# Gating layer 0's experts: four pairs on the hidden values and four on the input, or all eight on the input

## What was changed

All eight pairs of layer 0 are gated on the input. The four spreads for pairs of `hidden` and the four multiplications that followed them become two spreads and two multiplications of the input for the other two halves, for each image. No `up` of layer 0 now comes before the gates in the streams' dependencies, and the input buffer for gated `x` has four blocks instead of two. Layer 1 is as it was.

```diff
-ON_HIDDEN = (4, MIXED_PAIRS)
-GATINGS = ((("x", 0), ("h", 0), ("h", 1), ("x", 1), ("h", 2), ("h", 3)),
+ON_HIDDEN = (0, MIXED_PAIRS)
+GATINGS = ((("x", 0), ("x", 1), ("x", 2), ("x", 3)),
            (("x", 0), ("h", 0), ("x", 1), ("h", 1)))
-X_BLOCKS = 2
+X_BLOCKS = 4
```

## What the kernel has to compute

```python
logits = jnp.einsum('bsd,de->bse', x, gate_w) + gate_b
probs = jax.nn.softmax(logits, axis=-1)
top_probs, top_idx = jax.lax.top_k(probs, 2)
top_probs = top_probs / jnp.sum(top_probs, axis=-1, keepdims=True)
dispatch = jnp.sum(jax.nn.one_hot(top_idx, n_experts, dtype=x.dtype) * top_probs[..., None], axis=-2)
h1 = jnp.einsum('bsd,edh->bseh', x, w1)
h2 = jnp.einsum('bsd,edh->bseh', x, w2)
hidden = jax.nn.silu(h1) * h2
expert_out = jnp.einsum('bseh,eho->bseo', hidden, w3)
return jnp.einsum('bseo,bse->bso', expert_out, dispatch)
```

## The kernel as it stood

| | us |
|---|---|
| median of 3 runs (lowest to highest) | 196.41 (196.38 to 196.66) |
| the profiled execution, its time | 198.54 |
| its span on the slowest core, core 1 | 196.6 |
| spans of the 8 cores | 189.1 to 196.6 |
| busy on core 1: PE, DVE, ACT, POOL | 172.9, 117.2, 68.8, 27.7 |

### Its profile

One profiled execution on the slowest core, in us unless ns is written; L12 is line 12 of the kernel. 1 busy time (PEld: TensorE's weight loads), 2 busy tenths in 40 slices (PEclk: granted clock), 3 DMA queues, 4 the chain that ended last, 5 costly groups with the idle time before them and its releaser, 6 DMA issues.

```text
span 196.6 us, 4513 instructions; the slowest of 8 cores (189.1 to 196.6 us)
## 1 busy us (share of the span) xinstructions
PE 172.9 (88%) x1858; PEld 114.5 (58%) x1858; DVE 117.2 (60%) x275; ACT 68.8 (35%) x124; POOL 27.7 (14%) x37
## 2 busy tenths in 40 slices
PE   0999999994869978999399959999999998999991
PEld 0779889863535547444356544257766865666660
DVE  0040099959996962475936763339744969655543
ACT  2250334066222242643102223832442253444430
POOL 8310044141400001200001530000001700000000
PEclk9999999999556997579759985999999999999998
DMA  4999999970000000000000000000000000000000
GB/s 69 258 294 305 330 312 316 314 269 1 2 0 0 3 2 3 0 0 0 0 3 0 5 0 0 3 0 0 3 3 0 3 5 13 3 0 3 3 5 13
DMA packets 5556, 12.52 MB, mean 64 GB/s; under 512 B 1664, under 2 KB 2432, under 8 KB 5536
## 3 DMA queue, kind: packets, MB, share of 16 engines
q1 hardware_dynamic: 5536, 12.23, 20.6%
HBM read 12.10 MB, written 0.13 MB: 62 GB/s over the span
## 4 chain that ended last, share of the span: by engine, by line
PE 65%; DVE 21%; issue 4%; ACT 3%; POOL 3%; DMA 2%; SPq 0%; DVEq 0%
PE up L633 27%; PE bank L660 13%; PE up L556 6%; PE bank L533 4%; PE bank L608 3%; DVE prod L899 3%; PE bank L685 3%; DVE prod L875 3%; PE bank L519 2%; DVE hidden L999 2%; DVE scores L880 2%; DMA centre_sb<-in_centre 2%; PE bank L524 2%; POOL gex L1133 1%; POOL rstd L1106 1%
## 5 line engine op out<-in xcount | busy, mean ns | idle before, releaser
L633 PE MATMUL up<-square_then_plain,weights 64*64 64x256 f32 x560 | 68.1, 430 | 0.1
L785 ACT ACTIVATE silu<-up 128x512 f32<-128x512 f32 (+1 forms) x60 | 35.3, 590 | 69.2 <-PE up L633 69.2
L633 PE MATMUL up<-gated_x,weights 64*64 64x256 f32 x384 | 52.7, 395 | 1.5 <-DVE hidden L999 1.0
L999 DVE TENSOR_TENSOR hidden<-silu,up 128x512 f32<-128x512 f32 (+1 forms) x60 | 40.2, 675 | 20.9 <-ACT silu L785 16.4
L633 PEld LDWEIGHTS up<-square_then_plain,weights 64*64 64x64 f32 x560 | 34.9, 150 | 12.5 <-issue 6.3
L660 PE MATMUL bank<-hidden,weights 64*64 64x256 f32 x472 | 34.2, 386 | 0.3 <-DVE hidden L1006 0.3
L633 PEld LDWEIGHTS up<-gated_x,weights 64*64 64x64 f32 x384 | 27.1, 138 | 12.0 <-issue 9.0
L660 PEld LDWEIGHTS bank<-hidden,weights 64*64 64x64 f32 x472 | 18.0, 134 | 7.3 <-DVE hidden L1006 0.7
L1106 POOL TENSOR_TENSOR rstd<-vare,minus_half 128x2 f32<-128x2 f32 x8 | 5.6, 697 | 86.4 <-DVE vare L848 86.4
L875 DVE TENSOR_TENSOR prod<-qkv_maps 128x768 f32<-128x768 f32 x4 | 5.8, 1494 | 12.9 <-ACT qkv_maps L757 12.9
L519 PE MATMUL bank<-X,centre_sb 128*128 128x256 f32 x16 | 6.4, 501 | 6.6 <-DMA centre_sb<-in_centre 4.9
(11 more groups left out here) (138 smaller groups left out, 199.7 us busy)
## 6 DMA issues: line engine op xcount, KB each, us to landing
weights<-in_f_chunks SPq DMA_DIRECT2D x14, 384.0 KB, 16.5
toeplitz<-in_toep SPq DMA_DIRECT2D x4, 768.0 KB, 12.6
conv_weights<-in_conv SPq DMA_DIRECT2D x3, 576.0 KB, 7.3
conv_weights<-in_conv SPq DMA_DIRECT2D x1, 384.0 KB, 10.5
conv_weights<-in_conv SPq DMA_DIRECT2D x1, 288.0 KB, 4.2
weights<-in_f_chunks SPq DMA_DIRECT2D x1, 288.0 KB, 15.8
sel_raw<-in_sel SPq DMA_DIRECT2D x1, 178.0 KB, 6.9
X<-in_x SPq DMA_DIRECT2D x1, 128.0 KB, 2.9
```

The costliest lines, as they stand in the source:

```text
L633: last = pe.matmul(up_blocks(i)[half, block], W[rows, s, at:at + CH], source[rows], start=True, stop=True)
L785: act.activation(S[:, i % 2, 0:n].rearrange("p (b n) -> p b n", n=PIX), found, ACT.Silu).then_inc(silued, 1)
L999: dve.tensor_tensor(blocks(HB[:, i % HB_DEPTH]), blocks(S[:, i % 2]), linear, ALU.mult).then_inc(made, 1)
```

## A guess before measuring

It took VectorE and TensorE as both nearly full while image 0's experts run beside image 1's attention, and TensorE alone after about 98 us. +2.0 + 0.1 - 1.0 = +1.1 us gave 197.5 us, range 193.8 to 200.5.

## Measured

Slower: a run takes 2.7% more time than it did.

The changed kernel took 201.89 us (median of 4 runs, 201.53 to 202.15) against 196.53 us (196.38 to 196.71) for the kernel before, run beside it: slower by 2.7%, a ratio of 1.0271 with a 95% interval of 1.0251 to 1.0291. The spans of its eight cores are 197.3 to 200.0 us; before they were 189.1 to 196.6 us.

What follows compares the result with a forecast made beforehand.

Steps and rivals of the forecast that it cites:

- The side and the place: Slower by over 0.2% at a chance of 0.52; loss mainly in image 0, +2.0 us, against +0.1 in image 1.
- the term for image 0: Image 0 of layer 0: displaced `up` pairs cost 3 us, less 0.9 of saved spreads there, so +2 us.
- The step that failed: Image 0: three `up` pairs, 0.9 to 1.0 us each at full clock, move behind the gates; +2 us after saved spreads.
- that stretch as full on both engines: Image 0's experts beside image 1's attention: VectorE busy 3.85 of 4 us, TensorE 3.52.
- Image 1: Lambda products can fill TensorE during the pick: about 1 us lost for the first gated input, 0.9 saved in spreads; +0.1 us.
- a shorter hole behind the lambda layer: Image 0's lambda layer may come earlier and shorten the hole at 94 to 98 us: -1 us.
- the forecast's two separate sums: Image 0's loss, +2.0 us, and image 1's, +0.1 us, each reckoned for its image and then added.
- The way named to the other side: Image 1's attention ends sooner, its pick runs under image 0's `up`s: 193.7 us; faster by over 0.2% had chance 0.36.
- The savings: Both images: VectorE sheds about 2.8 us of multiplications, TensorE about 1.7 us of spreads (eight matmuls).

## Looking back

### Why the prediction was wrong

The forecast was 197.5 us, slower by 0.6%, with a range of 193.8 to 200.5. The measured 201.89 us is slower by 2.7%. The side and the place were right, the size was not: the term for image 0 was +2 us, and with only image 0 changed the kernel took 4.6 us longer (201.28 against 196.72).

**Main cause.** In image 0 of layer 0 no `up` product can run before the gates, so TensorE has 1.98 us of work between 50 and 58 us where it had 6.34 (core 7 after, core 1 before), and the pairs of `up` that ran there move behind the gates. Image 0's layer ends 5.9 us later (mean of the cores, 76.71 against 70.85), and the mean span grows by 6.4 us. With image 0 left as it was and only image 1 changed, the kernel took 194.74 us, faster than the 196.56 of the kernel before; with only image 0 changed it took 201.28 us, against 201.89 for both.

**The step that failed: three pairs of `up`, at 0.9 to 1.0 us each and so 3 us, less 0.9 us of saved spreads, +2 us.** (A spread is the pair of matmuls that puts gates on all partitions. 3 less 0.9 is 2.1; the sum took 2.0.) It was too small in its clock, in its count and in what it left out.

The clock. It priced the moved pairs at full clock, and they ran at half: the first four pairs after the hole took 3.69 and 3.36 us for each two, where two at full clock take 1.94. The profile before had shown the level, as its clock was 0.50 from 50 to 62 us on core 1, and the step did not ask what the clock does when the early work is taken away. The idle stretch put the full clock off from about 62 us on core 1 before to about 68 on core 7 after. Matmuls that compute nothing, put into the hole of the changed kernel, show this price alone. With 22 of them, the work of two and three quarter pairs, the mean clock over 58 to 64 us was 0.79 (0.83 in the kernel before, and 0.50 on seven of eight cores in the changed one), and image 0's layer ended 1.5 us sooner than in the changed kernel; the time was 201.24 us. With 44, and the full clock already at about 55 us on one core looked at, it ended 2.9 us sooner, and the kernel took 198.41 us, 3.5 us less than without. The Trainium skill says of this in "TensorE: Matmul & The Clock Gate", Part 1, "What's actually happening", that "the default state is throttled, and activity releases the throttle"; the traces agree, as useless activity released it.

**What the clock does not explain is the larger part.** With 22 extra matmuls and nearly the former clock, image 0's layer still ends 4.4 us later than before (75.21 against 70.85). No run takes this rest apart, but the traces of one core account for it. Core 7 has full clock from 58 us both in the kernel before and in the one with 22 extra matmuls. Before (chain of waits, then the timeline):

```profile
59.19 1.09 PE up L633 x16
...
69.58 0.43 DVE X L1018
```

```profile
56.95 1.09 PE L633 MATMUL up<-square_then_plain,weights 64*64 64x256 f32 x16
...
71.04 0.61 PE L574 MATMUL bank<-gelued_values,projw 128*128 128x128 f32 x4
```

With 22 extra matmuls, the chain of waits:

```profile
59.42 1.96 PE up L644 x32
...
63.46 1.96 PE up L644 x32
...
66.88 0.64 PE bank L574 x4
67.52 1.94 PE up L644 x32
...
70.33 1.86 PE up L644 x32
...
73.48 0.63 PE bank L519 x2
...
74.77 0.43 DVE X L1029
```

Before, the `up` at 59.19 us is the fifth pair: the fourth ran at 56.95. On all eight cores of the kernel before, four pairs stood ahead of the first gated one, and the step counted three. In the other kernel the `up` at 59.42 is the first pair, so four more are to come, 3.8 us (1.94 + 1.86). And the projection of image 1's attention (L574) and the first step of its norm (L519) now stand ahead of image 0's last `down`, 1.3 us (0.64 + 0.63), where the projection had come after image 0's layer, at 71.04. With the start 0.2 us later this makes an estimated 5.3 us, and the end came 5.2 us later (74.77 against 69.58). Of the two saved spreads only one, 0.4 us, was still ahead at that point, and not the 0.9 that the step took off; small waits make up for it. The 1.3 us are work that only changed its place. The saved multiplications brought nothing here: VectorE was busy 3.85 of 4 us at 62 to 66 and at 66 to 70 us on core 1 before, and 2.46 and 1.04 of 4 us on core 7 after. The step had taken that stretch as full on both engines, but VectorE's load was the work that TensorE's early products had made possible.

**Image 1: +1 us for the first gated input against 0.9 of saved spreads, and -1 us for a shorter hole behind the lambda layer.** Taken alone the direction was right and the size too small: changed in image 1 only, the kernel gains 1.8 us (194.74 against 196.56). In the changed kernel the gain does not come. The timeline of TensorE on core 7 after:

```profile
86.71 1.94 PE L685 MATMUL bank<-toeplitz,lam_v_turned_padded 128*32 128x512 f32 x8 [0.64 <-ACT lam_q_turned L797]
88.57 0.61 PE L588 MATMUL bank<-ident_sb,gate_pair 128*32 128x128 f32 x2
89.11 1.94 PE L685 MATMUL bank<-toeplitz,lam_v_turned_padded 128*32 128x512 f32 x8
```

and on core 7 of the kernel in which only image 1 was changed:

```profile
78.85 2.78 PE L685 MATMUL bank<-toeplitz,lam_v_turned_padded 128*32 128x512 f32 x24
83.21 0.39 PE L588 MATMUL bank<-ident_sb,gate_pair 128*32 128x128 f32 x2 [1.58 <-DVE gate_pair L990]
```

There the products of image 0's lambda layer (L685) run ahead of the turned gates of image 1 (L588), within the pick (the steps of VectorE that choose image 1's experts) and at full clock. In the changed kernel the pick's last result is written at 86.76 us, and the first lambda product starts only at 86.71, at half clock: from 82 to 86 us the clock is 0.50 on all eight cores after, where before it was 1.00 on six of eight. So the traces show the forecast's two separate sums to be linked: image 1 had its early work for TensorE from image 0, and image 0 was late. No run isolates this. The hole behind the lambda layer was hardly shortened: it came later, and TensorE is busy 1.36 of 4 us at 96 to 100 us on core 7 after, where it had been 1.50 at 94 to 98 on core 1 before.

**The way named to the other side: image 1's attention finishes sooner and its pick runs under image 0's products.** The first half came about: in the mean of the cores the attention's last step on VectorE started at 59.5 us and not at 69.6. But the projection stood in TensorE's stream behind image 0's products, until 68.7 us in the mean (72.3 before), and image 1's logits came at 80.4 us where they had come at 79.3. So nothing of the lead was left at the pick.

**The savings** were right in size: 2.8 us of VectorE (117.2 to 114.4) and eight rows of spreads. They did not shorten the kernel, as the engines waited for each other there.

### What to carry to other kernels

Work that needs nothing from a chain of short dependent steps is worth more than its length while that chain runs: it fills TensorE then, it brings the clock up for what follows, and it may itself be the supply of the next stage. So count the moved matmuls from the trace, price them at the clock that they will find, ask whether the removal changes that clock, and look which other work the new order puts ahead of them. Here two early pairs of eight in each image were enough (194.91 us), and four in image 0 with none in image 1 did as well (194.74 us). Where two streams of work fill each other's waits, a delay in one is also a loss of filler in the other, and sums made for each alone don't add.

### What was not expected of the hardware

TensorE gained from work that nobody uses: 44 extra fp32 matmuls of 64x64 by 256 in an idle stretch of 8 us made the kernel 3.5 us faster (198.41 against 201.89 us), while half as many gave 0.65 us, within the intervals. The cores of one execution came to the full clock at different moments for the same stream of instructions: with 22 such matmuls the clock over 58 to 64 us was 1.00 on two cores and 0.58 on another, and image 0's layer ended at 74.7 and 74.8 us on those two and at 76.7 us on the third. The earliest end, 73.8 us, was on a core with 0.88, so the clock in that stretch is not all that differs. One core of one execution can mislead by 3 us here, and the means over eight cores were needed. Each fp32 matmul of the program stands as two rows in the trace (32 and 12 of them gave 64 and 24 rows).
